# Blank products on TensorE outside the loop, input waits where the inputs are read, and one copy moved from ScalarE to VectorE

## The chip, the cores and the metric

The kernel runs on one core of a Trainium2 chip. The metric is the device time of one execution in microseconds (us); lower is better. The engines are named as the profile names them: PE (TensorE, matmuls), PEld (its weight loads), DVE (VectorE), ACT (ScalarE), POOL (GpSimd) and SP (SyncE, which here only issues DMAs). Each engine runs its own stream of instructions in order; semaphores tie the streams together.

## The reference

Eight sequences of 512 tokens with 128 features go through three residual steps, each behind a layer norm:

```
x = x + 0.5 * ffn(layernorm(x))     # token shift mix, r = sigmoid(.W_r), k = relu(.W_k)^2, r * (k W_v)
x = x + attn(layernorm(x))          # 16 heads of 32 + 64 (rotary), three attentions, gated and summed
x = x + 0.5 * ffn(layernorm(x))     # the same feed-forward weights again
```

The three attentions share their queries. One is causal over latent keys, one is over 32 chosen tokens (those with the largest score `x @ w_imp`, in order of position), one is causal over keys projected from x. All inputs, and all matmuls but the mask's, are float32.

## The kernel before

Everything is unrolled into one long program. An iteration is one batch (of B = 8) and one group of four heads (G = 4), so there are 32 iterations of 20 slots each (`NS = 20`). A slot on PE is: the `extras` of the slot (projections, transposes, products with values), a `score_step` (scores of up to 512 keys into one of three PSUM banks), and a `transpose_step` of the probabilities of four slots earlier. DVE takes the row maxima (`max_step`) and moves every other transposed block, ACT takes the exponentials (`exp_step`) and moves the other blocks, POOL multiplies with the inverse sums (`normalise_step`).

Beside the attention of batch b, the loop makes the inputs of batch b + 1 (first feed-forward, layer norms, latents, choice of the 32 tokens: `make`, placed by the table `MADE` at slots counted from the batch's start) and finishes batch b - 1 (second feed-forward: `finish`, table `FIN`). For batch 0 the same `make` steps stand alone ahead of the loop, one after the other; here that stretch is called the prologue. In it the engines hand work to each other and PE waits often. Behind the loop, `finish` for the last batch stands alone too (the epilogue).

Small products on PE share two PSUM banks, `x_bank`, which alternate in the order of the list `SEQ`: a product may begin when the one two places earlier in the list has been read (`begin`, table `read_by`). The chosen keys are one of these: PE turns them (`kst`, slot 3), somebody copies them out to `ksh` and signals `s_ksh`, PE uses `ksh` in slot 6. In the second iteration of each batch but the last, `MADE` puts `a_r` into slot 4 behind `v1`, so `a_r` waits for the bank that `kst` filled, and so for the copy.

The inputs: SP loads batch 0 first, batch 1 near the end of the prologue's loads, and batches 2 to 7 inside `NOW0`'s slots, behind `head(NOW0)`. DVE waits for all seven at once, ahead of the loop over batches, which begins at slot 11 (`CUT`) of iteration 0: `dve.wait_ge(s_xin, 16 * (B - 1))`. What reads them on DVE is `moments` in `make`, slot 12 of the batch before.

Of the kernel before, what the change touches and what calls it, by code (L numbers as in the profile page):

```python
# [15 lines left out]
DK = NOPE + ROPE  # L16
# [108 lines left out]
def macaron_kernel(nc, x, wr_t, wk_t, wv_t, mu_r, mu_k, w_lat, w_gate, w_imp, g_q, g_kv,  # L125
                   wc, wq, wl, wp, ident_c, mask_c, block_c, iota_c, cosk_c, sink_c,
                   coskr_c, sinkr_c, out):
    with ExitStack() as ctx:
        def sb(name, shape, dt=F32):
            return ctx.enter_context(nc.sbuf_tensor(name, shape, dt))  # L130

        def sem(name):
            return ctx.enter_context(nc.semaphore(name))
# [24 lines left out]
        def shared(rows, width, stage):  # L158
# [26 lines left out]
        table = sb("table", [128, 1])  # L185

# [49 lines left out]
        s_const, s_late, s_x0, s_xin, s_cvt, s_masks, s_power, s_wlz = (  # L236
            sem(n) for n in ("s_const", "s_late", "s_x0", "s_xin", "s_cvt", "s_masks", "s_power", "s_wlz"))
# [7 lines left out]
        s_xz, s_turn, s_turnl = (sem(n) for n in ("s_xz", "s_turn", "s_turnl"))  # L245
# [43 lines left out]
        def unit_done(now, name, d=0):  # L289
            return s_unit[name], number(now, name, d) + 1  # L290
# [33 lines left out]
        def _(sp):  # L324
# [75 lines left out]
            load_x(1, s_xin)  # L400
# [69 lines left out]
        def _(pe):  # L470
# [271 lines left out]

            pe.wait_ge(s_ident, 16)
            make(MADE0, "a_xt")
            pe.wait_ge(s_ffn, N_FFN)
            for name in BATCH_UNITS[1:5]:
                make(MADE0, name)
            pe.wait_ge(s_const, N_CONST)
            for name in BATCH_UNITS[5:-2]:
                make(MADE0, name)  # L750
# [7 lines left out]
            for name in BATCH_UNITS[-2:]:  # L758
                make(MADE0, name)
            chosen_projections(NOW0, 0)  # L760
            pe.wait_ge(s_masks, 2)
# [17 lines left out]
            for name in FIN_UNITS:  # L779
                finish(END, name)  # L780
# [3 lines left out]
        def _(act):  # L784
# [91 lines left out]
            def extras(now, n):  # L876
                it = now.it
                if n == 2:
                    take(now, "kw_n", w_out[:, 0:T], s_kwn)
                if n == 3:  # L880
                    act.wait_ge(*unit_done(now, "kst"))
                    act.activation(ksh[:], bank_of(now, "kst")[0:DK, 0:128], ACT.Copy).then_inc(s_ksh, 1)
                if n == PV_OLD:
                    take(now, "s2t", p2t[:], s_s2t)
                if n == 4:
                    act.wait_ge(s_gb, now.batch + 1)
                    take(now, "v1", v1[:], s_v1, scale=gb[:, 0:1])
                if n == 7:
                    take(now, "vw", vw[:], s_vw, scale=gb[:, 2:3])
                if n == 9:  # L890
                    act.wait_ge(s_d2, it + 1)
                    act.activation(p2[:], p2[:], ACT.Exp).then_inc(s_p2, 1)
                if n == 10 and not now.last:
                    take(now, "q_n", q_out[:, 0:T], s_qn, 1)
                if n == 12:
                    take(now, "p2t", p2t[:], s_p2t)
                if n == 13 and not now.last:
                    take(now, "k1_n", k_out[:], s_k1n, 1)
                if now.made is not None:
                    make(now, now.s0 + n)  # L900
                if now.fin is not None:
                    finish(now, now.s0 + n)
# [153 lines left out]
        def _(dve):  # L1056
# [56 lines left out]
            def make(now, s):  # L1113
                c = now.made
                xb = x_all[:, (c + 1) * T:(c + 1 + 1) * T]
                if s == 12:
                    moments(c, xb, m_xin, m_stats, m_mv, m_var, S1)
# [211 lines left out]
            def extras(now, n):  # L1329
# [4 lines left out]
                if n == 1:  # L1334
                    second_products(now, "kw_x2", 0, rope, T, 0, s_ropew)
                if n == PV_OLD and not now.first:
                    take_sum(it - 1)
# [32 lines left out]

            dve.memset(gk_s[:], 1.0).then_inc(s_cvt, 1)
# [15 lines left out]
            dve.wait_ge(s_masks, 2)  # L1387
# [14 lines left out]
            m.then_inc(s_turn, 1)  # L1402
            dve.wait_ge(s_turn, 1)
            chosen_keys_and_values(NOW0, 0)
            slots(NOW0, range(CUT))
            dve.wait_ge(s_xin, 16 * (B - 1))
# [72 lines left out]
```

## Time and profile before

| | |
|---|---|
| time, median of 3 | 1631.17 us (1629.53 to 1633.3) |
| time of the profiled execution | 1631.37 us |
| its span | 1629.6 us |
| PE busy | 1565.3 us (96%) |
| DVE busy | 1246.5 us (76%) |
| ACT busy | 976.0 us (60%) |
| POOL busy | 1332.7 us (82%) |

The span runs from the first to the last instruction of the profiled execution; the time has about 1.8 us around it. The prologue ends near 56.6 us, where PE begins the first score step; iteration 0 runs its slots 0 to 10 until about 82 us; a batch of four iterations then takes 193.9 us; the epilogue begins near 1603 us. A float32 matmul stands in the trace as two instructions, a float32 transpose as one, so `x8` for a helper of four products is usual. The duration of a PE row holds the pipeline's tail, so rows overlap; the rows of the chain of waits are the steps from one to the next. The granted clock (PEclk) is a share of full speed: 1.00 is 2.4 GHz, 0.50 is 1.2 GHz.

### The profile page before, as it was taken

What the parts mean: (1) busy time and instruction counts of PE and PEld (TensorE: products, weight loads), DVE (VectorE), ACT (ScalarE), POOL (GpSimd) and SP (SyncE); (2) the same over time, 40 slices, a digit from 0 to 9 for tenths busy, and PEclk for the clock granted to TensorE, in tenths of its full rate; (3) what the DMA queues carried; (4) which work ended last, traced back from release to release, by engine and by line L of the source; (5) the groups of instructions that cost most, each with busy time, mean ns of one, the idle gap of its engine ahead of it and who ended that gap; (6) DMA issues with size and microseconds to landing.
All of it is one profiled execution on the core that took longest, in us unless ns stands there. A gap on an engine that the chain in (4) does not pass through costs nothing.

```text
span 1629.6 us, 31029 instructions
## 1 busy us (share of the span) xinstructions
PE 1565.3 (96%) x10038; PEld 1006.4 (62%) x10038; DVE 1246.5 (76%) x3374; ACT 976.0 (60%) x2968; POOL 1332.7 (82%) x1257
## 2 busy tenths in 40 slices
PE   4889999999999999999999999999999999999995
PEld 2456666666666666666666666666666666666663
DVE  4678787788778787777868878678877879777763
ACT  2356665665656666566656666566666666556662
POOL 1578898888888898887988889888888888888883
PEclk9799999999999999999999999999999999999997
DMA  2322122212322213211222212221232221322220
GB/s 68 105 64 59 47 75 73 59 45 57 86 56 54 59 51 87 58 49 52 75 69 53 58 46 73 76 59 44 59 82 54 59 59 48 84 77 55 66 54 7
DMA packets 78911, 100.30 MB, mean 62 GB/s; under 512 B 19360, under 2 KB 37024, under 8 KB 78752
## 3 DMA queue, kind: packets, MB, share of 16 engines
q1 hardware_dynamic: 77200, 97.36, 22.6%
q8 instruction: 83, 1.36, 0.4%
q10 hardware_dynamic: 1552, 0.95, 0.2%
q14 instruction: 76, 0.62, 0.1%
HBM read 27.99 MB, written 2.10 MB: 18 GB/s over the span
## 4 chain that ended last, share of the span: by engine, by line
PE 72%; DVE 18%; POOL 6%; issue 2%; ACT 1%; DMA 1%; SPq 0%; POOLq 0%; DVEq 0%; ACTq 0%
PE bank L593 26%; PE bank L614 12%; PE bank L500 9%; PE bank L625 8%; PE bank L496 7%; POOL probs L989 5%; DVE negmax L1280 3%; PE bank L598 2%; DVE probs_t L1294 2%; DVE negmax L1275 2%; PE bank L636 2%; PE bank L718 1%; PE bank L490 1%; DVE p L1265 1%; PE bank L526 1%
## 5 line engine op out<-in xcount | busy, mean ns | idle before, releaser
L989 POOL TENSOR_SCALAR probs<-probs,linv 128x256 f32<-128x256 f32 (+3 forms) x1024 | 1117.7, 1103 | 227.1 <-DVE linv L1303 221.7
L797 ACT ACTIVATE probs<-bank,negmax 128x256 f32<-128x256 f32 (+3 forms) x1024 | 533.7, 526 | 515.6 <-DVE negmax L1280 407.8
L593 PE MATMUL bank<-heads 96*128 96x128 f32 (+3 forms) x2048 | 671.3, 440 | 1.9 <-issue 1.9
L1280 DVE TENSOR_REDUCE negmax<-bank 128x1 f32<-128x128 f32 (+2 forms) x768 | 366.6, 504 | 163.3 <-PE bank L601 99.3
L593 PEld LDWEIGHTS bank<-heads 96*128 96x128 f32 x2048 | 319.9, 191 | 169.0 <-issue 140.6
L614 PEld LDWEIGHTS bank<-ident,probs 128*128 128x128 f32 x2560 | 288.4, 141 | 170.9 <-issue 126.5
L614 PE MATMUL bank<-ident,probs 128*128 128x128 f32 x2560 | 385.6, 273 | 7.9 <-ACT probs_t L812 3.2
L797 ACT ACTIVATION_READ_ACCUMULATOR probs<-bank,negmax 128x1 f32 x1024 | 203.3, 199 | 0.0
L1294 DVE COPY probs_t<-bank 128x512 f32<-128x512 f32 (+2 forms) x384 | 179.2, 494 | 1.7 <-PE bank L614 1.7
L812 ACT ACTIVATE probs_t<-bank 128x128 f32<-128x128 f32 (+2 forms) x384 | 159.4, 453 | 1.8 <-PE bank L614 1.8
L1275 DVE TENSOR_REDUCE negmax<-bank 128x2 f32<-128x512 f32 x128 | 87.7, 686 | 57.7 <-PE bank L598 57.5
L598 PE MATMUL bank<-mask_b,ident_b 128*128 128x256 bf16 x384 | 105.6, 275 | 0.0
L500 PE MATMUL bank<-xtb,wcw_s 128*128 128x512 f32 x192 | 100.6, 606 | 0.0
L1303 DVE RECIPROCAL linv<-lsum 128x2 f32<-128x2 f32 (+1 forms) x640 | 97.1, 152 | 1.8 <-ACT probs L797 1.4
L500 PE MATMUL bank<-nqb,wq_s 96*128 96x512 f32 x186 | 95.8, 596 | 1.5 <-DVE p L1265 1.5
L957 POOL TENSOR_TENSOR heads<-heads 128x512 f32<-128x512 f32 x64 | 81.4, 1272 | 8.8 <-DVE heads L1244 8.8
L959 POOL TENSOR_TENSOR heads<-heads 128x512 f32<-128x512 f32 x64 | 87.6, 1369 | 0.0
L625 PE MATMUL bank<-probs_t,vw 128*32 128x512 f32 (+3 forms) x1024 | 76.9, 442 | 0.8 <-DVE probs_t L1294 0.8
L625 PE MATMUL bank<-probs_t,v 128*32 128x512 f32 (+3 forms) x1024 | 75.5, 436 | 0.0
L787 ACT ACTIVATE p2t<-bank 128x512 f32<-128x512 f32 x64 | 37.9, 593 | 43.0 <-PE bank L636 43.0
L601 PEld LDWEIGHTS bank<-mask_b,ident_b 128*128 128x128 bf16 x256 | 24.9, 97 | 62.0 <-issue 62.0
L598 PEld LDWEIGHTS bank<-mask_b,ident_b 128*128 128x128 bf16 x384 | 37.6, 98 | 37.4 <-issue 0.5
(163 smaller groups left out, 1828.4 us busy)
## 6 DMA issues: line engine op xcount, KB each, us to landing
heads<-heads SPq DMA_DIRECT2D x768, 64.0 KB, 2.0
wcs_s<-in_wc SPq DMA_DIRECT2D x32, 256.0 KB, 2.8
wcw_s<-in_wc SPq DMA_DIRECT2D x32, 256.0 KB, 2.7
heads<-k_out SPq DMA_DIRECT2D x128, 64.0 KB, 2.0
wq_s<-in_wq SPq DMA_DIRECT2D x32, 144.0 KB, 2.5
heads<-m_ck SPq DMA_DIRECT2D x32, 128.0 KB, 2.0
x_all<-in_x SPq DMA_DIRECT2D x8, 256.0 KB, 4.2
wp_s<-in_wp SPq DMA_DIRECT2D x32, 64.0 KB, 2.0
```

What stands on the lines that cost most here:

```text
L496: m = pe.matmul(o[:, n * 128:(n + 1) * 128], src[:, n * 128:(n + 1) * 128], w, start=True, stop=True)
L500: ended(pe.matmul(begin(now, name, d)[:], w, src, start=True, stop=True), name)
L593: pe.matmul(o[:, at:at + w], qh[:, h * T + qt * 128:h * T + w], (k1h, kwh)[a][:, h * T:h * T + w], start=(at == 0), stop=False)
L598: m = pe.matmul(blocks[:, ends[0]:ends[1] + 1:ends[1] - ends[0], :], ident_b[:], mask_b[:, None, :].broadcast_to([128, 2, 128]), start=Fal ...
L614: m = pe.transpose(o[:, k * 128:(k + 1) * 128], probs[:, p + k * 128:p + (k + 1) * 128], ident[:])
L625: m = pe.matmul(o_bank[32 * h:32 * h + 32, k * 128:T], v[:, k * 128 + 32 * h:k * 128 + 32 * h + 32], keys_of(a, h, k), start=False, stop=( ...
L797: m = act.activation(probs[:, p + at:p + at + w], s_bank[S_BANK[n]][:, at:at + w], ACT.Exp, bias=negmax[:, r:r + 1], accum_out=lsum[:, i:i ...
L812: m = act.activation(place(a, h, 1, qt)[:, 0], src[:, at:at + w].rearrange("p (k q) -> p k q", q=128), ACT.Copy)
L989: m = pool.tensor_scalar(cols, cols, linv[:, i + j:i + j + 1], None, ALU.mult)
L1275: m = dve.tensor_reduce(negmax[:, r:r + NT + 1:NT], src[:].rearrange("p (j k) -> p j k", j=2), axis=AX.X, op=ALU.max, negate=True)
L1280: m = dve.tensor_reduce(negmax[:, r:r + 1], src[:, at:at + w], axis=AX.X, op=ALU.max, negate=True)
L1294: m = dve.tensor_copy(place(a, h, 1, qt)[:, 0], src[:, at:at + w].rearrange("p (k q) -> p k q", q=128))
```

## The change

Three things are changed.

1. **Blank products.** A tile `blank` of zeros is filled by DVE at the very start, and `keep_on(count)` issues that many products of 128 x 512 bf16 from it into the first transpose bank, which nobody reads before it is written again. They stand in the prologue and in the epilogue, ahead of instructions that wait: 92 in the prologue and 34 in the epilogue. The loop has none.
2. **Input waits.** Batch 1's load signals its own semaphore `s_x1`. DVE's wait for all loads ahead of the loop is gone; `make` waits for `s_x1` in slot 12 when it makes batch 1, and for the other six loads when it makes batch 2.
3. **The chosen keys.** The copy of `kst` to `ksh` goes from ACT to DVE, in slot 3 ahead of `make` and of the row maxima, in all 32 iterations.

The semaphore `s_turn` is folded into `s_masks`, whose counts go up by one for the blank tile.

```diff
-        s_const, s_late, s_x0, s_xin, s_cvt, s_masks, s_power, s_wlz = (
+        s_const, s_late, s_x0, s_x1, s_xin, s_cvt, s_masks, s_power, s_wlz = (
...
-            load_x(1, s_xin)
+            load_x(1, s_x1)
...
+            def keep_on(count):
+
+                for _ in range(count):
+                    pe.matmul(t_bank[0][:], blank[:, 0:128], blank[:], start=True, stop=True)
+
+            pe.wait_ge(s_masks, 1)
+            keep_on(22)
             pe.wait_ge(s_ident, 16)
             make(MADE0, "a_xt")
             pe.wait_ge(s_ffn, N_FFN)
-            for name in BATCH_UNITS[1:5]:
+            keep_on(8)
+            make(MADE0, "a_r")
+            make(MADE0, "a_k")
+            keep_on(6)
+            make(MADE0, "a_v")
+            keep_on(24)
+            make(MADE0, "l_xt")
+            pe.wait_ge(s_const, N_CONST)
+            keep_on(2)
+            for name in ("lat0", "lat1", "imp"):
                 make(MADE0, name)
-            pe.wait_ge(s_const, N_CONST)
-            for name in BATCH_UNITS[5:-2]:
+            keep_on(17)
+            for name in ("tr_q", "tr_k"):
                 make(MADE0, name)
...
-            for name in BATCH_UNITS[-2:]:
-                make(MADE0, name)
+            keep_on(6)
+            make(MADE0, "codes")
+            keep_on(3)
+            make(MADE0, "gather")
             chosen_projections(NOW0, 0)
-            pe.wait_ge(s_masks, 2)
+            pe.wait_ge(s_masks, 3)
+            keep_on(4)
...
-            for name in FIN_UNITS:
+            for name, count in zip(FIN_UNITS, (20, 8, 0, 6)):
+                keep_on(count)
                 finish(END, name)
...
-                if n == 3:
-                    act.wait_ge(*unit_done(now, "kst"))
-                    act.activation(ksh[:], bank_of(now, "kst")[0:DK, 0:128], ACT.Copy).then_inc(s_ksh, 1)
...
                 if s == 12:
+                    if c == 1:
+                        dve.wait_ge(s_x1, 16)
+                    if c == 2:
+                        dve.wait_ge(s_xin, 16 * (B - 2))
                     moments(c, xb, m_xin, m_stats, m_mv, m_var, S1)
...
+                if n == 3:
+                    dve.wait_ge(*unit_done(now, "kst"))
+                    dve.tensor_copy(ksh[:], bank_of(now, "kst")[0:DK, 0:128]).then_inc(s_ksh, 1)
...
+            dve.memset(blank[:], 0.0).then_inc(s_masks, 1)
...
-            dve.wait_ge(s_xin, 16 * (B - 1))
             dve.wait_ge(s_xz, 1)
```

On PE in the prologue, from the token mix's first product (`wr_s`) to the latents (`wlat_s`), before:

```order
L496 MATMUL bank<-wr_s,m_xr 128x128 [waits s_m_mix,s_ffn]
L496 MATMUL bank<-wr_s,m_xr 128x128 x3
L500 MATMUL bank<-m_xk,wk_s 128x512 [waits s_m_xt,s_m_mix]
L496 MATMUL bank<-wv_s,m_kr 128x128 [waits s_m_sig,s_m_ka]
L496 MATMUL bank<-wv_s,m_kr 128x128 x3
L490 MATMUL bank<-ident,m_xn 128x128 [waits s_m_kr,s_m_xn2]
L490 MATMUL bank<-ident,m_xn 128x128 x3
L526 MATMUL bank<-wlat_s,m_xt 128x192 [waits s_m_gated,s_m_xt2,s_const]
```

and the same place on PE after the change:

```order
L747 MATMUL bank<-blank 128x512 [waits s_ffn]
L747 MATMUL bank<-blank 128x512 x7
L497 MATMUL bank<-wr_s,m_xr 128x128 [waits s_m_mix]
L497 MATMUL bank<-wr_s,m_xr 128x128 x3
L501 MATMUL bank<-m_xk,wk_s 128x512 [waits s_m_xt,s_m_mix]
L747 MATMUL bank<-blank 128x512 x6
L497 MATMUL bank<-wv_s,m_kr 128x128 [waits s_m_sig,s_m_ka]
L497 MATMUL bank<-wv_s,m_kr 128x128 x3
L747 MATMUL bank<-blank 128x512 x24
L491 MATMUL bank<-ident,m_xn 128x128 [waits s_m_kr,s_m_xn2]
```

The blanks stand in front of each product that waits for another engine; they themselves wait for nothing but the blank tile and, in two places, for a load that the product behind them needs too.

On DVE in slots 1 to 3 of iteration 0 (`heads` is the arena with the rotary products, `negmax` the row maxima, `linv` the inverse sums), before:

```order
L1244 TENSOR_TENSOR heads<-bank,cosk 128x512
L1280 TENSOR_REDUCE negmax<-bank 128x1 [waits s_s]
L1303 RECIPROCAL linv<-lsum 128x2 [waits s_exp]
L1275 TENSOR_REDUCE negmax<-bank 128x2 [waits s_s]
L1303 RECIPROCAL linv<-lsum 128x1 [waits s_exp]
L1280 TENSOR_REDUCE negmax<-bank 128x1 [waits s_s]
```

and after:

```order
L1266 TENSOR_TENSOR heads<-bank,cosk 128x512
L1302 TENSOR_REDUCE negmax<-bank 128x1 [waits s_s]
L1325 RECIPROCAL linv<-lsum 128x2 [waits s_exp]
L1297 TENSOR_REDUCE negmax<-bank 128x2 [waits s_s]
L1325 RECIPROCAL linv<-lsum 128x1 [waits s_exp]
L1360 COPY ksh<-bank 96x128 [waits s_unit_kst]
L1302 TENSOR_REDUCE negmax<-bank 128x1 [waits s_s]
```

The copy has come in between the inverse sums of slot 1 and the row maxima of slot 3; it waits for the turned keys, which PE makes ahead of the scores that the row maxima wait for.

On DVE at the start of the loop (slots 11 and 12 of iteration 0; `m_xin` is the copy of a batch's input that the layer norm reads), before:

```order
L1243 TENSOR_TENSOR heads<-bank,sink 128x512 [waits s_unit_q_x2,s_xz,s_xin]
L1244 TENSOR_TENSOR heads<-bank,cosk 128x512
L1280 TENSOR_REDUCE negmax<-bank 128x1 [waits s_s]
L1303 RECIPROCAL linv<-lsum 128x2 [waits s_exp]
L1290 COPY probs_t<-bank 128x2x2x128 [waits s_t]
L1059 TENSOR_SCALAR m_xin<-x_all 128x512
```

and after:

```order
L1265 TENSOR_TENSOR heads<-bank,sink 128x512 [waits s_unit_q_x2,s_xz]
L1266 TENSOR_TENSOR heads<-bank,cosk 128x512
L1302 TENSOR_REDUCE negmax<-bank 128x1 [waits s_s]
L1325 RECIPROCAL linv<-lsum 128x2 [waits s_exp]
L1312 COPY probs_t<-bank 128x2x2x128 [waits s_t]
L1077 TENSOR_SCALAR m_xin<-x_all 128x512 [waits s_x1]
```

The wait for the loads has moved five instructions down, and now names batch 1's load alone.

## Rows read from the trace of the kernel before

**Rows 1.** The page's chain of waits: shares of the span by engine.

```profile
PE 72%; DVE 18%; POOL 6%; issue 2%; ACT 1%; DMA 1%; SPq 0%; POOLq 0%; DVEq 0%; ACTq 0%
```

**Rows 2.** Stretches: length, busy us of PE, PEld, DVE, ACT, POOL, PEclk, DMA, GB/s.

```profile
31.30:48.20 16.90, 10.42 (x18) 3.75 (x16) 16.27 (x36) 3.33 (x7) 5.41 (x3) 0.62 0.25 82
56.60:62.40 5.80, 5.80 (x11) 2.75 (x12) 2.07 (x5) 1.02 (x4) 0.00 (x0) 0.50 0.19 66
84.60:88.20 3.60, 0.03 (x1) 0.00 (x0) 1.40 (x3) 0.00 (x0) 0.00 (x0) 0.79 0.27 49
```

**Rows 3.** Timeline of PE, prologue: start, duration, instruction, [idle before, what ended it].

```profile
8.93 1.08 PE L490 MATMUL bank<-ident,m_xn 128*128 128x128 f32 x4 [8.93 <-DVE m_xn L1082]
12.40 2.05 PE L496 MATMUL bank<-wr_s,m_xr 128*128 128x128 f32 x8 [2.39 <-DVE m_xr L1125]
...
17.51 2.07 PE L496 MATMUL bank<-wv_s,m_kr 128*128 128x128 f32 x8 [1.35 <-ACT m_kr L831]
25.69 1.12 PE L490 MATMUL bank<-ident,m_xn 128*128 128x128 f32 x4 [6.11 <-DVE m_xn L1082]
27.63 2.90 PE L526 MATMUL bank<-wlat_s,m_xt 128*128 128x192 f32 x8 [0.82 <-issue]
...
36.66 1.09 PE L538 MATMUL bank<-ident,m_latn 128*96 128x128 f32 x4 [4.27 <-DVE m_latn L1175]
...
38.69 5.68 PE L500 MATMUL bank<-m_nq,wq_s 96*128 96x512 f32 x6
...
56.56 2.05 PE L593 MATMUL bank<-heads 96*128 96x128 f32 x4 [1.87 <-issue]
```

**Rows 4.** Timeline of SP's DMA queue: the last query loads ahead of the first scores.

```profile
50.06 5.02 SPq L365 DMA_DIRECT2D heads<-heads  x8
```

**Rows 5.** Chain of waits: a bf16 product of 256 columns, prologue's end and loop.

```profile
58.60 0.21 PE bank L598
...
1587.58 0.11 PE bank L598
```

**Rows 6.** Timelines of DVE, PE and POOL at the start of the loop.

```profile
86.80 0.69 DVE L1243 TENSOR_TENSOR heads<-bank,sink 128x512 f32<-128x512 f32 x1 [4.74 <-DMA x_all<-in_x]
88.23 2.04 PE L500 MATMUL bank<-ckb,wl_s 96*128 96x512 f32 x2 [3.60 <-DVE heads L1244]
88.85 1.98 POOL L989 TENSOR_SCALAR probs<-probs,linv 128x128 f32<-128x128 f32 x2 [4.88 <-DVE linv L1303]
```

**Rows 7.** PE's waits: us in total, times, longest.

```profile
PE bank L496 <- ACT ksh L882: 6.6, 7, 0.9
```

**Rows 8.** Timelines of PE, DVE and ACT around that wait, second iteration of a batch.

```profile
504.26 1.13 PE L496 MATMUL bank<-wr_s,m_xr 128*128 128x128 f32 x8 [0.94 <-ACT ksh L882]
506.65 1.02 PE L500 MATMUL bank<-m_xk,wk_s 128*128 128x512 f32 x2
502.42 0.99 DVE L1125 SCALAR_TENSOR_TENSOR m_xk<-m_xt,mu,m_xk 128x512 f32<-128x512 f32 x1
504.72 0.68 ACT L787 ACTIVATE v<-bank,gb 128x512 f32<-128x512 f32 x1
```

**Rows 9.** Groups of instructions by shape: busy us, mean ns, idle before.

```profile
L1294 DVE COPY probs_t<-bank 128x128 f32<-128x128 f32 x128 | 34.4, 269 | 1.7 <-PE bank L614 1.7
L959 POOL TENSOR_TENSOR heads<-heads 128x512 f32<-128x512 f32 x64 | 87.6, 1369 | 0.0
```

**Rows 10.** Timelines of POOL and DVE: an addition on POOL beside a copy from PSUM.

```profile
484.59 1.29 POOL L959 TENSOR_TENSOR heads<-heads 128x512 f32<-128x512 f32 x1
484.80 0.67 DVE L1294 COPY probs_t<-bank 128x512 f32<-128x512 f32 x1
```

**Rows 11.** Timeline of PE in the epilogue.

```profile
1615.69 1.11 PE L490 MATMUL bank<-ident,m_xn 128*128 128x128 f32 x4 [5.32 <-DVE m_xn L1082]
1619.03 2.08 PE L496 MATMUL bank<-wr_s,m_xr 128*128 128x128 f32 x8 [2.23 <-DVE m_xr L1221]
...
1624.16 1.16 PE L496 MATMUL bank<-wv_s,m_kr 128*128 128x128 f32 x8 [1.35 <-ACT m_kr L874]
```

More of the change, by code:

```diff
@@ L185, in macaron_kernel @@
         table = sb("table", [128, 1])
+        blank = sb("blank", [128, T], BF16)
         m_xin, m_xn, m_xk, m_xr, m_kr, m_sig, m_xn2, m_xt2 = (
@@ L234, in macaron_kernel @@
         acc = sb("acc", [128, T])
-        s_const, s_late, s_x0, s_xin, s_cvt, s_masks, s_power, s_wlz = (
-            sem(n) for n in ("s_const", "s_late", "s_x0", "s_xin", "s_cvt", "s_masks", "s_power", "s_wlz"))
+        s_const, s_late, s_x0, s_x1, s_xin, s_cvt, s_masks, s_power, s_wlz = (
+            sem(n) for n in ("s_const", "s_late", "s_x0", "s_x1", "s_xin", "s_cvt", "s_masks", "s_power", "s_wlz"))
         F = {n: sem(f"s_f_{n}") for n in ("xin", "stat", "mv", "mean", "var", "rstd", "xn", "xt", "prev", "mix", "kr",
@@ L244, in macaron_kernel @@
                                           "rank", "code", "codel", "onehot", "selb")}
-        s_xz, s_turn, s_turnl = (sem(n) for n in ("s_xz", "s_turn", "s_turnl"))
+        s_xz, s_turnl = sem("s_xz"), sem("s_turnl")
         s_zero, s_gb, s_ident, s_ffn, s_scaled = (sem(n) for n in ("s_zero", "s_gb", "s_ident", "s_ffn", "s_scaled"))
@@ L1386, in _ @@
             dve.tensor_copy(mask_b[:], m_latn[:, 0:128]).then_inc(s_masks, 1)
-            dve.wait_ge(s_masks, 2)
+            dve.wait_ge(s_masks, 3)
             dve.wait_ge(s_zero, 1)
@@ L1401, in _ @@
                 m = dve.tensor_scalar(turn[:, at:at + src.shape[1]], src, float(H), None, ALU.mult)
-            m.then_inc(s_turn, 1)
-            dve.wait_ge(s_turn, 1)
+            m.then_inc(s_masks, 1)
+            dve.wait_ge(s_masks, 4)
             chosen_keys_and_values(NOW0, 0)
             slots(NOW0, range(CUT))
-            dve.wait_ge(s_xin, 16 * (B - 1))
             dve.wait_ge(s_xz, 1)
```

## The prediction

> **What bounds the kernel now.** I read the chain of waits first. It runs through PE for 72% of the span, then DVE 18% and POOL 6% [rows 1]: in the loop PE is the bound, and time is won there only where PE waits. Outside the loop the engines take turns, so a faster PE shortens the chain by what its own links lose. Next the stretches [rows 2], for the clock: the first score steps, 56.60 to 62.40, ran at 0.50 with PE busy all through (5.80 of 5.80 us). Then the timeline of PE. In the prologue the four-product helper L496 takes 2.07 us and in the loop 1.13 [rows 3, 8], so all of the prologue's products ran at the lower level; the column's 0.62 for 31.30:48.20 is a mean with a first part that it calls full and the durations don't bear out. In the epilogue the same helper takes 2.08 us and then 1.16 [rows 11]: low, then full. Last the waits: one stop of DVE at the loop's start, 4.74 us for the input loads [rows 6], and seven of PE for ACT's copy, 6.6 us together [rows 7].
>
> **Blank products, prologue.** A link of PE that doubles its clock does not quite halve: L496 saves 0.94 of 2.07 us [rows 3, 8], 0.9 of the half. On the chain, links that end ahead of 31.3 us: `a_r` and `a_k` from 12.40 to 16.16 (17.51 less its wait of 1.35), 3.76 us; `a_v`, 2.07; the transposes at 8.93 and 25.69, 1.08 and 1.12; the latents, 2.90 [rows 3]. Together 10.93 us, half of it 5.5, times 0.9 = 4.9 us.
>
> From 31.30 to 48.20 DVE is busy 16.27 of 16.90 us [rows 2]: it is the chain there, and a faster PE saves next to nothing on it. One side path counts. The first scores at 56.56 wait 1.87 us for something that is no engine; the query loads are issued until 55.08 (50.06 + 5.02), and their queue starts when the last third of the six products at 38.69 is read out [rows 3, 4]. That third, 5.68 / 3 = 1.9 us, gives 0.9 at the full clock. Then slots 0 to 2, 5.80 us at 0.50 [rows 2], give 2.9 x 0.9 = 2.6. Whether the clock still is full there is the open point: this end of the prologue has two waits with no blank in them, the one inside the six products and the one ahead of the first scores. After 3.60 us without PE work the clock had fallen, 0.79 in that stretch and 2.04 us for an L500 pair that takes 1.02 otherwise [rows 2, 6, 8]. Bounds: 0 and 3.5; I take the middle, 1.7, as the waits to come are shorter than 3.60, but not by much. Prologue: 4.9 + 1.7 = 6.6 us.
>
> The Trainium skill, "TensorE: Matmul & The Clock Gate" (Why this matters for your kernels), says that idle gaps between bursts of matmuls send the engine back to the low clock, and that activity is what lifts it. The rows of the stall agree. By this rule alone the end of the prologue gains nothing and the total would be 1613 us.
>
> What the blanks themselves cost: a bf16 product of 256 columns steps 0.11 us at the full clock and 0.21 at the low one [rows 5], so a blank of 512 is 0.22 or 0.43. At 0.22 the 24 ahead of 25.69 take 5.3 of 6.11 us, the 8 ahead of 12.40 take 1.8 of 2.39, the 6 ahead of 17.51 take 1.3 of 1.35, the 17 ahead of 36.66 take 3.7 of 4.27 [rows 3]: hidden, each by the wait that it stands in, and these waits are on other engines and don't shrink. The first 22 begin near 1 us and at the low level; they take between 4.8 and 9.5 us, and the transpose behind them has its input at 8.93, so they cost 0 or at worst some 1.5; I take 0. DVE's fill of the tile stands in its wait for the first input. Cost of all blanks: 0, with an end of some 17 us that is a rival below.
>
> **Blank products, epilogue.** The transpose at 1615.69 (1.11 us) and the stretch 1619.03 to 1622.81 (1624.16 less 1.35) of 3.78 us run at the low level; the last helper, 1.16, doesn't [rows 11]. (1.11 + 3.78) / 2 x 0.9 = 2.2 us. The 20 blanks take 4.4 of 5.32 us, the 8 take 1.8 of 2.23, the 6 take 1.3 of 1.35. Bounds 0 and 2.4.
>
> **Input waits.** DVE stood 4.74 us for the loads of batches 2 to 7; PE then stood 3.60 and POOL 4.88 [rows 6]. In the changed kernel DVE passes, and batch 1's load, issued before the prologue's work, is long there; batch 2's readers come a batch later. What would be late next: POOL and PE, but both idled through this very stretch, so they have no work that was held back and reappears. Gain 4.7 us. The low end is PE's 3.6; the high end adds what PE lost at the low clock after the stall, 1.0 on that L500 alone and at most some 2.4.
>
> **The copy on DVE.** Seven times, in the second iteration of a batch, PE stands 0.94 us for ACT's copy [rows 7, 8]. ACT reaches it late, behind an exponential and a move. DVE reaches its place in slot 3 at 502.42, where `m_xk` starts now [rows 8]; with the 128-column copy's 0.27 us [rows 9] the keys are out at 502.7, and PE, free at 503.32 (504.26 - 0.94), no longer waits. Queued behind the copy on DVE are `m_xk`, the maxima of slot 3 and with them the exponential and the read-out of `v` on ACT (504.72 + 0.68 = 505.40): 0.27 later at worst, 505.67. PE's `a_k`, which needs that bank, comes at 506.65 - 0.94 = 505.71 [rows 8]. So the whole 0.94 stays: 7 x 0.94 = 6.6 us. In the other 25 iterations the copy is on DVE, which the chain crosses for 18% [rows 1]; it stands ahead of maxima that wait for PE's scores, and PE makes the keys first, so mostly it fills idle time. Bounds: +6.6, and a loss of 32 x 0.27 = 8.6 if DVE were always the late one. I take +6.6.
>
> A second rule of the Trainium skill speaks against it: "SBUF — State Buffer" (Who interferes with whom) counts copies among the VectorE operations that can take the port pair shared with GpSimd and block it for a whole instruction. Here an addition on POOL took 1.29 us beside a copy from PSUM, its group's mean being 1.37 [rows 9, 10], so this kind of copy shows no such block. By the rule 8.6 us of copies would land on POOL, most of it in POOL's idle time.
>
> **Sum.** 6.6 + 2.2 + 4.7 + 6.6 = 20.1 us. The profiled execution took 1631.37 us (span 1629.6), 0.2 above the median of the runs. 1631.4 - 20.1 = 1611.3; I say 1611.
>
> **Rivals.**
> (a) *The wait for the keys comes back elsewhere.* For it: around 502 DVE has no idle time, and `a_k` follows within 0.04 us by the working above. Against it: PE's idle is explained by ACT's lateness alone. Then 6.6 goes: 1618.
> (b) *The start of the loop is bound by something else*, say the transfer of the window keys that the scores of slot 10 need, which must now keep up with a PE that is some microseconds earlier. Against it: PE, DVE and POOL all show idle ended by the one stall. The 4.7 goes: 1616.
> (c) *The blanks raise the clock, but each wait that they don't fill loses it again.* The 6.6 and 2.2 go: 1620. Against it: the listed blanks fill 77% or more of their waits.
> (d) *Slower: the blanks run at the low clock and outlast their waits.* One blank is then 0.43 us. Over: the first 22 by 1.5; 8 at 12.40 by 1.0; 6 at 17.51 by 1.2; 24 at 25.69 by 4.2; 17 at 36.66 by 3.0 [rows 3]; 20, 8 and 6 in the epilogue by 3.3, 1.2 and 1.2 [rows 11]. Sum 16.6 us against the loop's 4.7 + 6.6: 1631.4 - 11.3 + 16.6 = 1637. It decides when the clock stays low for more than half of the blanks of a wait. Against it: unbroken PE work lifted the clock near 62.4 us [rows 2] and between 1619.03 and 1624.16 [rows 11].
>
> **How the numbers follow.** Forecast 0.65, (a) 0.14, (b) 0.09, (c) 0.07, (d) 0.05. The forecast's own span is 1607 (prologue's end 1.8 more, the clock after the stall 2.4 more) to 1614 (prologue's end 1.7 less, a few tenths at each of the others). With (a) and (b) and part of the mixtures, 8 in 10 lie from 1606 to 1619. A measurement of this kernel tells 0.2%, about 3.3 us, from no change: all but (d) lie beyond that on the faster side; (d) is slower, and I leave 0.02 for a mixture that cancels. Faster 0.93, same 0.02, slower 0.05.
>
> **What would show it.** In the changed profile: L496 in the prologue at about 1.1 us; no idle before the products behind the blanks beyond a few tenths to 1 us; the first score step near 50 us; no wait of DVE on `x_all` at the loop's start; no wait of PE on `ksh`, and a batch that takes 0.9 us less than before; the epilogue's `a_r` twin at 1.1 us. It is wrong if a batch takes as long as before, if products of the prologue still take 2 us, or if a product behind blanks starts late with its input long there.

## The result, and the profile of the changed kernel

The changed kernel takes 1609.22 us (median of four runs, 1607.35 to 1609.63); the kernel before, run beside it, 1630.72. The ratio is 0.9864 with a 95% interval of 0.9847 to 0.9881: 1.4% faster, against a forecast of 1611 us. The profiled execution took 1609.63 us, the longest of the four; its span is 1607.8, against 1629.6 before: 21.8 us less.

From the page of the changed kernel, PE's share and the chain of waits by engine (they answer to [rows 1]):

```profile
PE 1579.1 (98%) x10164; PEld 1009.3 (63%) x10164; DVE 1246.1 (77%) x3407; ACT 973.3 (61%) x2936; POOL 1337.0 (83%) x1257
PE 70%; DVE 14%; POOL 12%; issue 2%; ACT 1%; DMA 0%; POOLq 0%; DVEq 0%; ACTq 0%
```

PE's share of the chain is about what it was; POOL's share has doubled. The reason is found with the last two experiments below.

Timeline of PE in the prologue and ahead of the first scores (start, duration, instruction, idle before and what ended it), to be laid beside [rows 3]:

```profile
1.17 7.00 PE L747 MATMUL bank<-blank 128*128 128x512 bf16 x22 [1.17 <-DVE blank L1396]
8.82 0.63 PE L491 MATMUL bank<-ident,m_xn 128*128 128x128 f32 x4 [0.65 <-DVE m_xn L1100]
11.75 1.16 PE L497 MATMUL bank<-wr_s,m_xr 128*128 128x128 f32 x8 [0.57 <-DVE m_xr L1147]
...
16.11 5.34 PE L747 MATMUL bank<-blank 128*128 128x512 bf16 x24
22.39 0.66 PE L491 MATMUL bank<-ident,m_xn 128*128 128x128 f32 x4 [0.94 <-DVE m_xn L1100]
...
23.83 1.57 PE L527 MATMUL bank<-wlat_s,m_xt 128*128 128x192 f32 x8 [0.35 <-ACT m_xt L855]
...
37.06 1.13 PE L501 MATMUL bank<-m_nq,wq_s 96*128 96x512 f32 x2 [2.10 <-DVE heads L1258]
...
42.66 0.40 PE L553 MATMUL bank<-ident,m_kr 1*128 1x1 f32 x4 [1.92 <-DVE m_kr L1220]
...
46.92 1.89 PE L747 MATMUL bank<-blank 128*128 128x512 bf16 x4
...
50.37 1.11 PE L594 MATMUL bank<-heads 96*128 96x128 f32 x4 [0.15 <-issue]
```

The four-product helper L497 takes 1.16 us where it took 2.05, the latents 1.57 where they took 2.90, and no input was late behind blanks: PE still idles 0.65 and 0.94 us behind the 22 and the 24. The first score step stands at 50.37 instead of 56.56.

The clock in that stretch (length, busy us of PE, PEld, DVE, ACT, POOL, granted clock, DMA share, GB/s):

```profile
44.00:46.00 2.00, 2.00 (x10) 1.83 (x8) 0.42 (x4) 0.00 (x0) 0.00 (x0) 0.50 0.47 111
48.00:50.00 2.00, 2.00 (x4) 0.67 (x2) 0.00 (x0) 0.00 (x0) 0.01 (x1) 0.55 0.41 98
50.00:52.00 2.00, 1.85 (x8) 1.06 (x8) 1.66 (x4) 0.00 (x0) 0.00 (x0) 1.00 0.65 205
```

It fell to 1.2 GHz behind the two unfilled waits (2.10 and 1.92 us), and the four blanks at 46.92 took 1.89 us, where the same row takes 1.04 at the full clock (e9_both); then, PE being busy but for 0.33 us, it was back at 2.4 GHz when the first score step began. Slots 0 to 2 therefore ran full: from the first score step to the fourth 4.84 us (50.37 to 55.21) instead of 7.92.

Timeline of DVE at the start of the loop, where before it stood for the loads [rows 6], and PE's waits in the loop (answering [rows 7]: us in total, times, longest):

```profile
85.72 1.46 DVE L1100 TENSOR_SCALAR m_xn<-m_xin,m_mv,m_rstd 128x128 f32<-128x128 f32 x4 [2.98 <-POOL m_rstd L970]
```

```profile
PE bank L615 <- ACT probs_t L829: 2.1, 6, 0.4
PE bank L615 <- ACT probs_t L833: 1.7, 7, 0.3
PE bank L501 <- DVE p L1287: 1.5, 8, 0.2
PE bank L615 <- POOL probs L1007: 1.2, 7, 0.2
```

DVE waits for no input any more; its 2.98 us for POOL here are no substitute, since they stand in a kernel that keeps the stall too (e2_copy below: again 2.98). PE's wait for `ksh` is gone. A wait for POOL is there seven times that stood there once before.

One DVE instruction per iteration (the copy of the sums) gives the batch period; the second batch of before, then of after:

```profile
317.55 0.69 DVE L1318 COPY acc<-bank 128x512 f32<-128x512 f32 x1 [0.67 <-PE bank L625]
511.45 0.69 DVE L1318 COPY acc<-bank 128x512 f32<-128x512 f32 x1 [0.67 <-PE bank L625]
```

```profile
300.83 0.69 DVE L1340 COPY acc<-bank 128x512 f32<-128x512 f32 x1 [1.34 <-PE bank L626]
493.94 0.69 DVE L1340 COPY acc<-bank 128x512 f32<-128x512 f32 x1 [1.34 <-PE bank L626]
```

193.90 against 193.11: 0.8 us less, not 0.94. Last the end of the loop and the epilogue [rows 11], on PE, and the clock of that stretch:

```profile
1584.38 4.49 PE L626 MATMUL bank<-probs_t,vw 128*32 128x512 f32 x32 [0.85 <-DVE probs_t L1316]
1589.69 1.16 PE L497 MATMUL bank<-wp_s,acc 128*128 128x128 f32 x8 [0.81 <-DVE acc L1340]
```

```profile
1582.40:1587.00 4.60, 3.73 (x20) 1.49 (x24) 0.76 (x2) 0.00 (x0) 0.00 (x0) 0.50 0.00 0
```

The epilogue's products run full. But the last 32 products with values, still ahead of the first blank there, took 4.49 us; at the full clock they take 2.36, and before they took 3.67:

```profile
1604.76 3.67 PE L625 MATMUL bank<-probs_t,vw 128*32 128x512 f32 x32 [0.85 <-DVE probs_t L1294]
```

Where the 21.8 us went, as differences between the two profiled executions. From `m_xn` of batch 1 to the first copy of the sums it is 23.84 us before, 21.97 after and 22.99 in e1_waits, which has the first edit but not the copy; so 0.85 of that is put to the clock behind the stall and 1.02 to the copy, and 4.89 more is the copy's from there to the last batch (1353.55 less 1348.66). The 0.85 belongs to this execution of before: e2_copy and e3_blanks keep the stall, and the same piece takes 21.96 us with the copy moved and 22.99 without.

| piece | predicted | found |
|---|---|---|
| up to the first score step (56.56 to 50.37) | 4.9, and 0 to 0.9 (half taken) | 6.19 |
| slots 0 to 2 | 0 to 2.6, half taken | 3.08 |
| DVE's wait for inputs | 4.7 | 4.82 |
| clock lost behind that stall | in the high end only | 0.85 |
| copy of the keys, seven batches | 6.6 | 5.91 |
| last transposes and products of the loop | none | -1.33 |
| epilogue | 2.2 | 2.28 |

### The profile page after: what moved, and what is told of

It is laid out like the page before. It is cut to its first block, busy times and chain, and to the rows that moved or that the text cites. A ratio compares the mean times of both kernels' runs of the same rounds, so it can differ in the third digit from the quotient of the medians.

```text
span 1607.8 us, 31280 instructions
## 1 busy us (share of the span) xinstructions
PE 1579.1 (98%) x10164; PEld 1009.3 (63%) x10164; DVE 1246.1 (77%) x3407; ACT 973.3 (61%) x2936; POOL 1337.0 (83%) x1257
## 4 chain that ended last, share of the span: by engine, by line
PE 70%; DVE 14%; POOL 12%; issue 2%; ACT 1%; DMA 0%; POOLq 0%; DVEq 0%; ACTq 0%
PE bank L594 25%; PE bank L615 12%; PE bank L501 10%; POOL probs L1007 8%; PE bank L497 7%; PE bank L626 7%; DVE negmax L1302 2%; PE bank L599 2%; PE bank L637 2%; DVE probs_t L1316 1%; POOL heads L977 1%; DVE negmax L1297 1%; POOL heads L975 1%; DVE p L1287 1%; PE bank L719 1%
```

## The experiments

Each was timed beside the kernel before on the same chip; ratios are to it, with 95% intervals.

### One part at a time

**e1_waits**: before, with the input waits alone.

```diff
+                    if c == 1:
+                        dve.wait_ge(s_x1, 16)
+                    if c == 2:
+                        dve.wait_ge(s_xin, 16 * (B - 2))
...
-            dve.wait_ge(s_xin, 16 * (B - 1))
```

> The kernel before with the input waits alone moved. Theory: the stop of 4.74 us goes and with it PE's fall to the low clock behind it, so the span is 5.0 to 5.9 us shorter than before (about 1624), DVE has no wait on x_all at the loop's start, and the batch still takes 193.9 us. Rival: another transfer or engine ends the same stop; then the span is within 1 us of before.

Measured: 1625.02 us, 0.996 (0.9945 to 0.9975).

**e2_copy**: before, with the copy on DVE alone.

```diff
-                if n == 3:
-                    act.wait_ge(*unit_done(now, "kst"))
-                    act.activation(ksh[:], bank_of(now, "kst")[0:DK, 0:128], ACT.Copy).then_inc(s_ksh, 1)
...
+                if n == 3:
+                    dve.wait_ge(*unit_done(now, "kst"))
+                    dve.tensor_copy(ksh[:], bank_of(now, "kst")[0:DK, 0:128]).then_inc(s_ksh, 1)
```

> The kernel before with only the copy of the chosen keys on DVE. Theory: the whole shortening of the batch comes from it, so the batch takes 193.1 us instead of 193.9, the span is 5 to 6 us shorter than before (about 1624), and in the second iteration of a batch PE no longer waits 0.94 us for the copy. Rival: the batch is shorter in the changed kernel because its loop starts in another state; then this kernel's batch stays at 193.9 us.

Measured: 1622.18 us, 0.9942 (0.9927 to 0.9957).

**e3_blanks**: before, with the blank products alone (the kernel after with the two other edits undone).

```diff
-                    if c == 1:
-                        dve.wait_ge(s_x1, 16)
-                    if c == 2:
-                        dve.wait_ge(s_xin, 16 * (B - 2))
...
-                    dve.wait_ge(*unit_done(now, "kst"))
-                    dve.tensor_copy(ksh[:], bank_of(now, "kst")[0:DK, 0:128]).then_inc(s_ksh, 1)
...
+            dve.wait_ge(s_xin, 16 * (B - 1))
```

> The kernel before with only the blank products. Theory: the first score step comes at about 50.4 us as in the changed kernel (6.2 us earlier), slots 0 to 2 run at the full clock (3 us more), the stop for the loads stays at 4 to 5.5 us, the batch at 193.9 us, and the epilogue gains 1 to 2.3 us: span 10 to 11.6 us shorter than before, about 1618.5. Rival: loads are issued no earlier, so that the stop grows by what the prologue gained; then the span is only some 2 us shorter.

Measured: 1620.08 us, 0.9928 (0.9911 to 0.9944).

DVE's waits from 60 to 100 us in e2_copy, then the same stretch's wait in e3_blanks, and PE's loop wait in e3_blanks:

```profile
DVE heads L1240 <- DMA x_all<-in_x: 4.1, 1, 4.1
DVE m_xn L1079 <- POOL m_rstd L949: 3.0, 1, 3.0
```

```profile
DVE heads L1264 <- DMA x_all<-in_x: 4.4, 1, 4.4
PE bank L497 <- ACT ksh L903: 6.6, 7, 0.9
```

Each part takes away its own wait and no other. From the seventh score step to `m_xn` of batch 1 it is 24.71 us in e1_waits and 24.72 in the kernel after, 28.91 and 29.24 with the wait left in (before 29.54): the stall's whole length is won, 4.2 to 4.8 us, and nothing is late in its place. The batch period is 193.9 us in e1_waits and e3_blanks and 192.9 in e2_copy. In e2_copy the edit wins 1.03 us between `m_xn` and the first copy of the sums (22.99 to 21.96) and 6.43 from there to the last batch, 7.46 together: more than the 5.91 found in the kernel after, for a reason that the last two experiments show. Its span is 11.9 us below before (1617.7), twice what its theory had; the other 4.4 us lie where the edit does not reach: the prologue, the stall and the clock behind it, and the loop's end. The first score step stands at 55.26 and 55.47 without blanks, at 50.83 with them. The ratios add up to 1.70% where the whole gives 1.36%; the intervals, some 0.15% each, nearly allow it, and part of it is seen: in e2_copy's profile the last products of the loop ran at the full clock (2.36 us) with nothing in that edit to do it.

### The blanks

**e4_no_tail**: after, without the last 13 blanks of the prologue.

```diff
-            keep_on(6)
             make(MADE0, "codes")
-            keep_on(3)
             make(MADE0, "gather")
...
-            keep_on(4)
```

> The changed kernel without the 13 blanks at the end of the prologue (6 ahead of the codes, 3 ahead of the gathering, 4 ahead of the first slot). Theory: these hold the clock for slots 0 to 2, which without them run at the low level again: the first score step still comes at 50.0 to 50.8 us, for it waits for the loads of the queries, but the scores of slot 3 come 2 to 3 us later than the 55.2 of the changed kernel, and the span is 2 to 3 us longer. Rival: slots 0 to 2 lift the clock by themselves, or it never falls; then slot 3 stays at 55 and the span within 0.5 us.

Measured: 1610.02 us, 0.987 (0.9855 to 0.9884), the kernel after within the error. The first score step comes at 50.30, no later for blanks at the low clock in after, but the next three take 7.56 us, the first 5.5 of them at 0.50, instead of 4.84. So the 2.7 us that the theory expected were lost there, but the time did not show them: the loop's end ran full in this profile (2.36) and was 2.6 us shorter, and the batches were 0.8 us shorter together. Neither lies in the edit.

**e5_double**: after, with 48 blanks where 24 stood.

```diff
-            keep_on(24)
+            keep_on(48)
```

> The changed kernel with 48 instead of 24 blanks ahead of the transpose at 22.39 us, where 0.94 us of idle time is left. Theory: a blank costs 0.22 us once the wait is full, so the transpose starts 24 x 0.22 - 0.94 = 4.2 us later and the whole prologue with it: span 4 to 4.5 us longer than the changed kernel. Rival: the chain has slack behind it, for the loads of the queries hold the first scores, and less than 2 us arrives.

Measured: 1614.41 us, 0.9894 (0.9875 to 0.9913). Timeline of PE:

```profile
16.12 10.52 PE L747 MATMUL bank<-blank 128*128 128x512 bf16 x47
26.48 0.60 PE L491 MATMUL bank<-ident,m_xn 128*128 128x128 f32 x4
```

A blank at the full clock steps 0.216 us (10.36 us from 16.12 to 26.48 for 48; one of their records is missing in the row). The transposes come 4.09 us later than in after: the 24 added are 5.18 us, and some 1.1 of that still hid in the wait. The first score step comes 4.6 us later. So a blank that outlasts its wait costs its length on the path, as rival (d) has it; at the count of the kernel after none does. The span grew by 5.9 us, more than the theory's 4 to 4.5, as slots 0 to 2 lost the clock too (6.52 us). The four runs lie between 1609.62 and 1615.51 us, the profiled one being the longest: the price is not the same in every execution.

**e7_filled**: after, with more blanks where the clock was seen to fall: ahead of `q_n` and `codes`, and behind the loop.

```diff
+                if name == "q_n":
+                    keep_on(8)
...
-            keep_on(6)
+            keep_on(13)
...
+                if n == 1:
+                    pe.wait_ge(s_exp, ITERS * NS - 2)
+                keep_on((0, 5, 0, 4)[n], s_bank[0])
                 transpose_step(END, n - T_LAG)
+            keep_on(3, s_bank[0])
             weighted_values(1, ITERS - 1)
+            keep_on(3, s_bank[0])
             project(END, -1)
```

> The changed kernel with more blanks: 8 ahead of q_n and 13 instead of 6 ahead of the codes, where the clock was lost in the changed kernel, and 5, 4, 3 and 3 in the last waits behind the loop, into a score bank that is read by then. Theory: the clock stays full through the whole prologue and epilogue; the last products with values (32 of them) take 2.3 instead of 4.5 us, so the span is 2 to 3 us shorter than the changed kernel, nearly all of it behind the loop, since in front of it the loads of the queries hold the first scores. Rival: the added blanks outlast their waits and give it back; then within 0.5 us or longer.

Measured: 1607.75 us, 0.9861 (0.9846 to 0.9876). Timeline of PE:

```profile
50.49 1.38 PE L594 MATMUL bank<-heads 96*128 96x128 f32 x4 [2.69 <-issue]
...
1584.11 2.36 PE L626 MATMUL bank<-probs_t,vw 128*32 128x512 f32 x32 [0.20 <-DVE probs_t L1323]
```

The loop's end is mended: 35.7 us from the last products of the loop proper to the end, after 38.3. The batches are 1.6 us shorter together, with no edit in the loop. The start is not: the clock was now full to 50 us, PE got through its work earlier and stood 2.69 us, and the clock fell there; first to fourth score step 6.53 us. What it stands for are the query loads, in SP's queue (after, then e12_pad of below, whose queue starts 1.06 later):

```profile
43.87 5.02 SPq L366 DMA_DIRECT2D heads<-heads  x8
```

```profile
44.93 5.03 SPq L367 DMA_DIRECT2D heads<-heads  x8
```

The first score step follows this start by 6.50 us in after (50.37) and 6.52 in e12_pad (51.45), as it did before (50.06 to 56.56 [rows 3, 4]); in all fourteen profiles the distance is 6.50 to 6.56 us, while the first score step itself lies anywhere from 50.30 to 56.56. That is why blanks at the low clock, from 43 to 48.6 us in after, cost nothing.

**e9_both** (e7_filled with e8_max_first, below) and **e10_all** (e9_both, with this):

```diff
             pe.wait_ge(s_masks, 3)
-            keep_on(4)
+            keep_on(15)
```

> The kernel after, with the two variants tried before put together: the blanks of e7_filled (8 more ahead of q_n, 13 instead of 6 ahead of codes, 15 behind the loop) and in the second iteration of a batch m_xk behind the maxima of slot 3 (e8_max_first). Theory A (both gains are real and lie in different places): batch period 192.9 us, first multiplication with new keys at 1.0 us again, last weighted values 2.36 us, profiled span about 1604, time 1605.5 us, ratio 0.984 to 0.986. Theory B (what e8_max_first won is the clock at the loop's end alone, which e7_filled holds too): time as e7_filled, 1607 to 1608 us. Theory on slots 0 to 2: PE still stands some 2.7 us for the query loads ahead of the first score step (4 blanks stand there as in the kernel after), so the clock falls and first score step to fourth takes about 6.5 us.

> As e9_both, with 15 instead of 4 blanks behind the chosen projections, ahead of the first score step. Theory A: slots 0 to 2 run at 0.50 in e3_blanks, e5_double and e7_filled because PE stands 2.7 us without work before the first score step, which waits for the query loads and not for PE; 11 more blanks of 0.22 us (2.4 us) fill that, the first score step stays near 50.5 us, first to fourth takes 4.84 instead of 6.53 us, and the time falls 1.7 us below e9_both. Theory B: the clock of slots 0 to 2 is set by something earlier, and filling this wait changes nothing: 6.5 us again. Theory C: the clock is low before the wait as in the kernel after (blanks of 0.43 us), so the 15 blanks take 6.5 us, outlast the wait, and the first score step comes up to 2 us later.

Measured: e9_both 1607.52 us, 0.985 (0.9835 to 0.9865); e10_all 1606.0, 0.9842 (0.9828 to 0.9856). PE's first score steps in e9_both, then in e10_all with the blanks ahead of them:

```profile
50.35 2.05 PE L594 MATMUL bank<-heads 96*128 96x128 f32 x4 [2.67 <-issue]
...
58.31 1.02 PE L594 MATMUL bank<-heads 96*128 96x512 f32 x2
```

```profile
45.74 3.41 PE L747 MATMUL bank<-blank 128*128 128x512 bf16 x15
...
50.30 1.11 PE L594 MATMUL bank<-heads 96*128 96x128 f32 x4 [0.30 <-issue]
...
55.14 1.02 PE L594 MATMUL bank<-heads 96*128 96x512 f32 x2
```

Both gains of e9_both came (a batch takes 192.74 us, the loop's end runs full at 2.36), but slots 0 to 2 took 7.96 us, not the expected 6.5, and the time came out 2 us above its theory A. By the time alone theory B would stand; the period is what speaks for A. With 0.30 us of idle time left instead of 2.67, slots 0 to 2 run full: 4.84 us, the first score step being where it was. In this pair the wait for the query loads is what drops the clock. Yet the two spans differ by 1.4 us only (1605.6 and 1604.2): e10_all's batches took 192.98 us, e9_both's 192.74, with the same code in the loop.

### The copy

**e6_copy_g1**: after, with the copy on DVE in the second iteration of a batch only.

```diff
+                if n == 3 and now.g != 1:
+                    act.wait_ge(*unit_done(now, "kst"))
+                    act.activation(ksh[:], bank_of(now, "kst")[0:DK, 0:128], ACT.Copy).then_inc(s_ksh, 1)
...
-                if n == 3:
+                if n == 3 and now.g == 1:
```

> The changed kernel with the copy on DVE only in the second iteration of each batch, on ACT in the other three. Theory: the gain of 0.77 instead of 0.94 us a batch is lost in that same iteration, behind the copy; the other copies cost nothing, so the batch stays at 193.1 us and the span within 0.5 us. Rival: the other copies delay DVE's row maxima; then the batch falls to about 193.0 and the span by 1 to 1.5 us.

Measured: 1609.78 us, 0.9869 (0.9851 to 0.9888); a batch 193.07 us, as in e5_double, where all the copies are on DVE. The 24 copies that went back to ACT cost DVE nothing that shows.

**e8_max_first**: after, with `m_xk` of that slot behind the row maxima instead of ahead of them.

```diff
-                if now.made is not None:
+                if now.made is not None and now.s0 + n != 23:
...
+                    if now.made is not None and now.s0 + n == 23:
+                        make(now, 23)
```

> The changed kernel with m_xk behind the row maxima of slot 3 instead of ahead of them (second iteration of each batch). Theory: the rest of 0.17 us a batch is lost because a_k's bank is read late: v is read out on ACT behind the exponential that these maxima release; with the maxima 0.73 us earlier PE's step from a_k to the next product falls from 0.99 back to 0.86 us, and the batch from 193.1 to 193.0 us, the span by about 1 us. Rival: it is lost elsewhere, or m_xk becomes late for a_k; then the batch stays or grows.

Measured: 1607.48 us, 0.9859 (0.9844 to 0.9873). PE around the place, and ACT's read-out of `v`, in after; then PE in e8_max_first:

```profile
485.81 1.06 PE L497 MATMUL bank<-wl_s,ckb 96*128 96x128 f32 x8
486.70 1.06 PE L497 MATMUL bank<-wr_s,m_xr 128*128 128x128 f32 x8
...
489.07 1.10 PE L501 MATMUL bank<-m_xk,wk_s 128*128 128x512 f32 x2
490.01 1.03 PE L594 MATMUL bank<-heads 96*128 96x128 f32 x4
...
488.25 0.68 ACT L808 ACTIVATE v<-bank,gb 128x512 f32<-128x512 f32 x1
```

```profile
488.71 1.02 PE L501 MATMUL bank<-m_xk,wk_s 128*128 128x512 f32 x2
489.57 1.03 PE L594 MATMUL bank<-heads 96*128 96x128 f32 x4
```

In after `a_r` follows `v1` by 0.89 us where before it took 1.99 (502.27 to 504.26). But the score step behind `a_k` comes 0.13 us later than it could: `a_k` starts 0.49 us behind the transposes ahead of it (0.44 before and in e8_max_first), and from 489.07 to 490.01 is 0.94 (0.86 there): `v` left the bank only at 488.25 + 0.68, behind the exponential of the delayed maxima. That is the row that the prediction had within 0.04 us. With the maxima first it is gone, and a batch takes some 0.13 us less (192.74 in e9_both against 192.87 in e7_filled). The span of e8_max_first is 2.0 us below that of after, twice what the theory expected; 0.84 of it is again the clock at the loop's end.

**e11_all_pad** and **e12_pad**: e10_all and after, with 64 columns of a scratch tile filled on DVE ahead of the scaling of the latents.

```diff
                     dve.wait_ge(M["rs"], c + 1)
+                    dve.memset(pad[:], 0.0)
                     dve.tensor_tensor(o[:, :, 0:QL], v[:, :, 0:QL], m_rms[:, 0:NT, None].broadcast_to([128, NT, QL]),
```

> As e10_all, but VectorE fills a scratch tile of 64 columns that nobody reads, between its wait for m_rms and the scaling of the latents (m_latn, slot 57 of a batch), so that it starts the scaling about 0.1 us later. In the kernel after and in e10_all the scaling (0.56 us) and POOL's first product of probabilities with inverse sums begin within 0.05 us of each other, POOL's takes 1.00 instead of 0.62 us, and PE then waits 0.17 us for POOL in each of seven batches; in the kernel before and in e9_both the scaling takes 0.73 us, POOL's product 0.62, and PE does not wait. Theory A (the two engines stand in each other's way, and which of them pays hangs on a start within some tens of ns): with POOL ahead the scaling takes 0.73 us in most batches, PE's waits for POOL's probs go from 7 to 0 or 1, the batch period falls from 192.98 to 192.75 us, time 1.6 us less than e10_all: 1604.4 us, span about 1602.6. Theory B (POOL's long product has another cause, with DVE's length only going along): 7 waits and 192.98 us as before.

> The kernel after with that scratch fill on VectorE alone. Theory A: PE's waits for POOL's probs go from 7 to 0 or 1, the batch period from 193.13 to 192.87 us, time 1.6 us less than the kernel after where the clock at both ends of the loop falls as in it: 1607.6 us. Theory B: 7 waits and 193.13 us as before.

Measured: e11_all_pad 1605.38 us, 0.9838 (0.9824 to 0.9852), span 1602.7; e12_pad 1607.49, 0.9852 (0.9838 to 0.9866). The intervals overlap with those of e10_all and of the kernel after, so that the fill helps is read from the profiles and not from the times. The place in the second batch: POOL's product of 128 columns and DVE's scaling, before, after and in e12_pad:

```profile
396.72 0.62 POOL L989 TENSOR_SCALAR probs<-probs,linv 128x128 f32<-128x128 f32 x1
396.77 0.73 DVE L1175 TENSOR_TENSOR m_latn<-m_lat,m_rms 128x384 f32<-128x384 f32 x1
```

```profile
380.02 1.00 POOL L1007 TENSOR_SCALAR probs<-probs,linv 128x128 f32<-128x128 f32 x1
380.07 0.56 DVE L1197 TENSOR_TENSOR m_latn<-m_lat,m_rms 128x384 f32<-128x384 f32 x1
```

```profile
380.82 0.61 POOL L1008 TENSOR_SCALAR probs<-probs,linv 128x128 f32<-128x128 f32 x1
380.94 0.66 DVE L1199 TENSOR_TENSOR m_latn<-m_lat,m_rms 128x384 f32<-128x384 f32 x1
```

Both begin when POOL's `m_rms` is done. Before, DVE paid (0.73) and POOL was through in 0.62; after, DVE was quick (0.56), POOL paid (1.00), and PE then waited 0.17 us for the probabilities, the row with 7 among PE's waits above. Without POOL beside it, in the prologue, DVE's scaling takes 0.53. With DVE held back (it starts 0.12 us behind POOL instead of 0.05), POOL is quick and that row is in neither profile; a batch takes 192.75 us in e11_all_pad and 192.88 in e12_pad, against 192.98 in e10_all and 193.12 in after. This also is POOL's doubled share: it is 12% of the chain in the four profiles in which PE waits for POOL in every batch (after, e5_double, e6_copy_g1, e10_all) and 6% in the three in which it never does (e9_both, e11_all_pad, e12_pad). The Trainium skill, "SBUF — State Buffer" (Who interferes with whom), says that a VectorE instruction with two SBUF inputs contends with a GpSimd instruction that reads SBUF, and that the order of issue decides who is held up. The traces agree on the contention; by the recorded starts POOL was first in all three, so which of the two pays cannot be read from these starts when they lie 0.05 us apart.

## Why the prediction came out, and where its steps missed

**Start of the prologue** (4.9 us): held. The links have the predicted lengths (L497 1.16, latents 1.57) and the blanks are hidden. The size flatters it a little: e1_waits and e2_copy, with before's code there, reached the transposes at 24.42 and 24.58 where the profile of before has 25.69, so some 1.2 of the 6.19 us lay in that execution. From the transposes at 36.66 and, after, 31.42 to the start of the query loads (50.06 and 43.87) it is 0.95 us less; the other 5.24 are this term, and without the 1.2 it is some 4.0.

**End of the prologue** (1.7 of 0 to 3.5): mis-sized. The side path over the six products came (those 0.95 us, and the scores follow the load queue by the same 6.5 us), and slots 0 to 2 gave 3.08, more than the 2.6 of its upper bound; together 4.0, above the stated 3.5. The step that failed is the condition I put on it, that the waits without blanks were short enough to keep the clock. They were not: it fell at 43.0. It was full again for the scores because PE, at half speed, worked through the wait for the loads. In e3_blanks, with the same blanks, the order was the other one and slots 0 to 2 took 6.53 us; in e6_copy_g1, e8_max_first and e12_pad, again with the same blanks, 4.83 to 4.84. So 1.7 lay between two outcomes and was an estimate of neither. Rival (c)'s mechanism, an unfilled wait that loses the clock, is there at both ends of the loop, though not at its size. (Against it the prediction says that the blanks fill 77% or more of their waits; by its own numbers the 8 ahead of 12.40 fill 74%.) The Trainium skill, "TensorE: Matmul & The Clock Gate" (Why this matters for your kernels), says that idle gaps between bursts of matmuls send the engine back to the low clock. The traces of e9_both and e10_all agree, 2.67 us against 0.30; in e12_pad the clock stayed full behind 2.90 us, so the gap's length alone did not decide it here.

**Input waits** (4.7): 4.82, and 24.71 us in e1_waits alone to the same place; nothing came late in its stead, so rival (b) falls. The clock lost behind the stall gave 0.85 more, which stood in the high end only, and which the profiles of e2_copy and e3_blanks, with the stall, did not lose.

**Copy** (7 x 0.94 = 6.6): found 5.91. "So the whole 0.94 stays" failed, from both sides. The step at `a_r` won 1.10, more than the wait itself; `a_k` gave back 0.13 for `v`, and the tie of POOL and DVE some 0.23 per batch in this execution, some 100 us away from the edit; together 0.74, against 0.79 by the periods. The second of these losses is the larger, and it does not come with the copy as such: e2_copy has it in one of its seven batches and gained 7.46 us, e9_both in none. Rival (a) had the first of these losses right in kind, at a seventh of its price per batch. The second rule was read too widely in the prediction: the Trainium skill, "SBUF — State Buffer" (Who interferes with whom), says that a copy can take the shared ports when its operands meet certain conditions; the 8.6 us counted every copy. At the copies nothing showed: POOL's three products beside one took 3.43 us in after as before. Contention showed at another instruction.

**Epilogue** (2.2, found 2.28): held, but the working began one step too late. The last transposes and the 32 products ahead of it, outside every blank, lost 1.33 us (0.45 and 0.86 of it at these two) by an earlier fall of the clock; in the four kernels with blanks there (e7_filled, e9_both, e10_all, e11_all_pad) the products take 2.36 us, in the ten profiles without them between 2.36 and 4.50.

The errors partly cancel: 2.7 us more than predicted in the prologue (1.2 of them in the execution of before) and 0.85 behind the stall, against 0.7 less by the copy and 1.3 less at the loop's end. That the sum was only 1.7 us off is in part luck.

## What to carry to other kernels

Fill every wait ahead of work that is on the path, not most of them: the clock can be lost in the one left open (here behind 2.67 us), and a faster engine makes that one longer when a transfer sets its end. Before adding filler, find what releases the work behind it; filler is free up to that moment, even at half speed, and costs its full length beyond it. When a wait of a steady loop goes, measure the period and look for what changed far from the edit: two engines released by one event can swap which of them is slow.

## What the runs showed that was not expected

The granted-clock column and the durations differ at the very start. Two stretches of after, columns as above:

```profile
1.20:5.00 3.80, 3.80 (x10) 1.32 (x11) 0.84 (x4) 0.00 (x0) 0.78 (x3) 1.00 0.60 139
5.00:8.00 3.00, 3.00 (x14) 1.23 (x12) 1.70 (x12) 1.49 (x2) 1.02 (x1) 1.00 0.89 268
```

The column has 1.00 in both, but of the 22 blanks 8 to 10 lie in the 3.80 us of the first (two rows cross the edge) and 12 to 14 in the 3.00 of the second: 0.38 to 0.48 us each, then 0.21 to 0.25. The first ones ran at the low level, and the lift came near 5 us. It is the same in before, and for longer: the column has 1.00 for the stretch 8.90:17.00 too, where the helper L496 took 2.05 us, as it does at the low level. The same wait ahead of the first scores lost the clock at 2.67 us in e9_both and not at 2.90 us in e12_pad, where the clock had been low until near 43.6 us:

```profile
51.45 1.11 PE L595 MATMUL bank<-heads 96*128 96x128 f32 x4 [2.90 <-issue]
```

The stall at the loop's start varies too: PE stood 3.60 us before and the clock fell within it, 3.30 in e3_blanks and it fell some 1.3 us behind it, 2.97 in e2_copy and it stayed at 1.00. And e12_pad, with the PE instructions of after, lost the clock some 10 us earlier than after (the first four of the six products with `wq_s` took 3.49 us, in after 1.96), which put its first score step 1.08 us later. What decides it was not isolated. And the loop itself has two periods with the same code, 0.24 us apart, by the POOL and DVE tie: 192.74 and 192.98 in e9_both and e10_all, which share the loop; with DVE held back five of the six full periods of e11_all_pad are at most 192.78 and one is 192.92. The fastest version here, e11_all_pad, is 0.26% below the kernel after by their ratios, with intervals that overlap.
